# Anchor results summed on chip into ten packed tiles, with their scatter-additions between the anchor tiles and the routed tiles

### What is the reference?

```python
logits = x @ gate_weight.T
scores = jax.nn.sigmoid(logits)
...                                              # groups masked, six of 32 experts kept per token
tw = jnp.take_along_axis(scores, topidx, axis=-1)
tw = tw / (tw.sum(-1, keepdims=True) + 1e-20) * ROUTED_SCALE
...
routed = jnp.einsum('te,teh->th', cw, eo)        # six experts of hidden width 128 for each token
shared = jax.nn.silu(x @ shared_w_gate) * (x @ shared_w_up) @ shared_w_down
lg = topidx[:, 0] // (E // L)                    # one of 16 anchors for each token
ag = jnp.einsum('th,lhi->tli', x, anchor_w_gate) # anchors have hidden width 64
au = jnp.einsum('th,lhi->tli', x, anchor_w_up)
ao = jnp.einsum('tli,lih->tlh', jax.nn.silu(ag) * au, anchor_w_down)
anchor = jnp.einsum('tl,tlh->th', acw, ao)
out = routed + shared + ANCHOR_ALPHA * anchor
```

### What does the change do?

The rows of the 16 anchor lists are numbered in one sequence, packed without gaps into ten tiles of 128 rows. An anchor tile is the meeting of one list with one packed tile; there are at most 10 + 16 - 1 = 25 of them, and the program still runs 25. A tile's rows are loaded shifted, so that they lie on their partitions of the packed tile. VectorE adds the weighed result of each anchor tile, and the tokens of its rows, into the packed tile in an SBUF tensor `ring` (`accumulate`); ScalarE no longer weighs them. Once all 25 anchor tiles are accumulated, GpSimd issues ten scatter-additions from `ring`, and then one for each of the 87 routed tiles. So 97 stand where 112 stood. The table of the tiles, made once on VectorE, gets more columns; a row in DRAM is 290 values wide where it was 305; the first 32 tiles are unrolled, and a loop has twelve tiles in its body where it had four. Another DMA clears a part of the lists' padding.

The core of the diff:

```diff
-ROW = D + LISTS + 1
+ALPHA_COL, TOKEN_COL = D + EXPERTS, D + EXPERTS + 1
+ROW = TOKEN_COL + 1
...
-ANCHOR_TILES = (TOKENS + ANCHORS * (P - 1)) // P
+ANCHOR_PACKED = -(-TOKENS // P)
+ANCHOR_TILES = ANCHOR_PACKED + ANCHORS - 1
...
+RING = D + 1
+SUM_ROWS = NT * TP
+SPARE_ROW = SUM_ROWS + 16
+SUMS = SPARE_ROW + 2 * 96
...
+LEAD, BODY, TURNS = 32, 12, 6
+FIRST_ROUTED = ANCHOR_TILES
+ANCHOR_CHAIN = 0
...
+def adds_before(i):
+
+    return sum(not is_anchor(k) for k in range(i % CH, i, CH)) + (ANCHOR_PACKED if i % CH == ANCHOR_CHAIN else 0)
...
+def in_turn(fn, u, j):
+
+    return fn(u) if j is None else j * (fn(u + BODY) - fn(u)) + (2 * fn(u) - fn(u + BODY))
...
+            for i in range(LEAD):
+                body(i, i, None)
+            with eng.Fori(1, TURNS + 1) as j:
+                for q in range(BODY):
+                    body(BODY * j + (LEAD - BODY + q), LEAD + q, j)
+            for i in range(LEAD + BODY * TURNS, XT):
+                body(i, i, None)
...
+            for k, c in enumerate(LAST_CHAINS):
+                sp.wait_ge(added[c], 16 * adds_before(XT + c))
...
-            def add_rows(i, u, anchor):
-
+            def add_rows(i, u, j):
+
+                if is_anchor(u):
+                    return
                 c = u % CH
-                pool.wait_ge(Y_ok, i + 1)
+                pool.wait_ge(Y_ok, in_turn(routed_before, u, j) + 1)
                 pool.nop(nofuse=True)
                 pool.indirect_dma_start(sums_d[c], bass.IndirectOffsetOnAxis(ap=tok[:, c:c + 1], axis=0),
                                         Y[:, c, :], None, compute_op=ALU.add).then_inc(added[c], 16)
 
+            c = ANCHOR_CHAIN
+            pool.wait_ge(acc_ok, ANCHOR_TILES)
+            pool.wait_ge(tok_ok, 1)
+            for t in range(ANCHOR_PACKED):
+                pool.indirect_dma_start(sums_d[c], bass.IndirectOffsetOnAxis(ap=tok_anchor[:, t:t + 1], axis=0),
+                                        ring[:, t * RING:t * RING + D], None, compute_op=ALU.add).then_inc(added[c], 16)
             groups(pool, add_rows)
...
-                pe.matmul(B[6 + u % 2][:, 0:D], H[:, u % 2, :], W[:, bass.ds(e, size)][:, at:at + D],
+                n = ANCHOR_HIDDEN if anchor else HIDDEN
+                pe.matmul(B[6 + u % 2][:, 0:D], H[0:n, u % 2, :], W[0:n, bass.ds(e, size)][:, at:at + D],
...
+                if u > 0 and not is_anchor(u - 1):
+                    weigh(i - 1, u - 1, j)
+
+            def weigh(i, u, j):
+                c = u % CH
                 act.wait_ge(D_ps, i + 1)
                 act.wait_ge(meta_ok, i + 1)
-                if not isinstance(i, int) or i >= CH:
-                    act.wait_ge(added[u % 4], (i - u % 4) * (16 // CH))
-                act.copy(tok[:, u % 4:u % 4 + 1], tok_of[:, bass.ds(i, 1)])
-                act.activation(Y[:, u % 4, :], B[6 + u % 2][:, 0:D], ACT.Copy, scale=wcol[:, bass.ds(i, 1)]).then_inc(Y_ok, 1)
+                if adds_before(u) > 0:
+                    act.wait_ge(added[c], 16 * in_turn(adds_before, u, j))
+                act.copy(tok[:, c:c + 1], tok_of[:, bass.ds(i, 1)])
+                act.activation(Y[:, c, :], B[6 + u % 2][:, 0:D], ACT.Copy, scale=wcol[:, bass.ds(i, 1)]).then_inc(Y_ok, 1)
...
-            step(dve.tensor_scalar(cnt_i[:, :], counts, float(P - 1), None, ALU.add))
-            step(dve.tensor_scalar(cnt_i[:, :], cnt_i[:, :], 7, None, ALU.logical_shift_right))
-            step(dve.tensor_copy(tiles_of, cnt_i[:, :]))
-            dve.tensor_tensor_scan(ends[:, 0:EXPERTS], ones[:, 0:EXPERTS], tiles_of[:, 0:EXPERTS],
-                                   float(ANCHOR_TILES), ALU.mult, ALU.add)
-            step(dve.tensor_tensor_scan(ends[:, EXPERTS:LISTS], ones[:, 0:ANCHORS], tiles_of[:, EXPERTS:LISTS],
-                                        0.0, ALU.mult, ALU.add))
-            step(dve.tensor_tensor(starts, ends, tiles_of, ALU.subtract))
+            step(dve.tensor_scalar(cnt_i[:, 0, :], counts, float(P - 1), None, ALU.add))
+            step(dve.tensor_scalar(cnt_i[:, 0, :], cnt_i[:, 0, :], 7, 7, ALU.logical_shift_right, ALU.logical_shift_left))
+            dve.tensor_copy(mine[:, 0:E], cnt_i[:, 0, 0:E])
+            step(dve.tensor_copy(mine[:, E:LISTS], counts[:, E:LISTS]))
...
+            dve.tensor_tensor_scan(row_end[:, 0:E], ones[:, 0:E], mine[:, 0:E], 0.0, ALU.mult, ALU.add)
+            step(dve.tensor_tensor_scan(row_end[:, E:LISTS], ones[:, E:LISTS], mine[:, E:LISTS], 0.0, ALU.mult, ALU.add))
+            dve.tensor_scalar(cnt_i[:, 0, :], row_end, float(P - 1), None, ALU.add)
+            step(dve.tensor_tensor(row_start, row_end, mine, ALU.subtract))
...
+            step(dve.scalar_tensor_tensor(t_c, lead_c, number, used_c, ALU.add, ALU.mult))
+            dve.scalar_tensor_tensor(place_c, t_c, float(RING), of_anchor, ALU.mult, ALU.mult)
+            step(dve.scalar_tensor_tensor(lo_c, t_c, -float(P), start_c, ALU.mult, ALU.add))
...
+            step(dve.tensor_scalar(edges[:, :, :].rearrange("p a b -> p (a b)"), B[1][:, 0:2 * P], pcol, None, ALU.is_gt))
+            step(dve.tensor_tensor(valid[:, :], edges[:, 1, :], edges[:, 0, :], ALU.subtract))
...
+            def place_of(i):
+                return entry(mybir.EngineType.DVE, 3, i, (ANCHOR_PACKED - 1) * RING)
+
             def take_rows(i, v):
 
-                dyn = not isinstance(i, int)
+                at = entry(mybir.EngineType.DVE, 2, i, ALPHA_COL)
+                mask = valid[:, bass.ds(i, 1)]
+                if is_anchor(v):
+                    token = ring[:, bass.ds(place_of(i) + D, 1)]
                 dve.wait_ge(T_ps, i + 1)
-                if dyn or i >= 2:
+                if not isinstance(i, int) or i >= 2:
                     dve.wait_ge(U_ps, i - 1)
                 dve.tensor_copy(GT[:, v % 2, :, :].rearrange("p k s -> p (k s)"), B[v % 2][:, 0:D]).then_inc(gt_ok, 1)
-                at = entry(mybir.EngineType.DVE, 2, i, ROW - 1)
-                dve.tensor_tensor(wcol[:, bass.ds(i, 1)], G[:, v % 4, bass.ds(at, 1)], fresh[:, bass.ds(i, 1)], ALU.mult)
-                dve.tensor_copy(tok_of[:, bass.ds(i, 1)], G_i[:, v % 4, ROW - 1:ROW]).then_inc(meta_ok, 1)
-
-            def hidden(i, u, anchor):
+                dve.tensor_tensor(wcol[:, bass.ds(i, 1)], G[:, v % 4, bass.ds(at, 1)], mask, ALU.mult)
+                if is_anchor(v):
+                    if not isinstance(i, int) or i >= 1:
+                        dve.wait_ge(meta_ok, i)
+                    dve.scalar_tensor_tensor(token, G[:, v % 4, TOKEN_COL:ROW], mask, token, ALU.mult, ALU.add).then_inc(meta_ok, 1)
+                else:
+                    dve.tensor_copy(tok_of[:, bass.ds(i, 1)], G[:, v % 4, TOKEN_COL:ROW]).then_inc(meta_ok, 1)
+
+            def accumulate(i, v, j):
+
+                total = ring[:, bass.ds(place_of(i), D)]
+                dve.wait_ge(D_ps, i + 1)
+                dve.wait_ge(meta_ok, i + 1)
+                if anchors_before(v) > 0:
+                    dve.wait_ge(acc_ok, in_turn(anchors_before, v, j))
+                dve.scalar_tensor_tensor(total, B[6 + v % 2][:, 0:D], wcol[:, bass.ds(i, 1)], total,
+                                         ALU.mult, ALU.add).then_inc(acc_ok, 1)
+
+            def hidden(i, u, j):
                 dve.wait_ge(silu_ok, i + 1)
-                if anchor:
-                    if isinstance(i, int) and i < 2:
-
-                        dve.memset(H[ANCHOR_HIDDEN:P, u % 2, :], 0.0)
+                if is_anchor(u):
                     n = ANCHOR_HIDDEN
                     ups = B[2 + u % 2][n:2 * n, 0:P]
                 else:
                     n = HIDDEN
                     ups = B[2 + u % 2][:, P:2 * P]
                 dve.tensor_tensor(H[0:n, u % 2, :], S[0:n, u % 2, :], ups, ALU.mult).then_inc(H_ok, 1)
-                if not isinstance(i, int) or i + 2 < XT:
+                if is_anchor(u - 1):
+                    accumulate(i - 1, u - 1, j)
+                if j is None and i == ANCHOR_TILES:
+                    dve.wait_ge(meta_ok, ANCHOR_TILES)
+                    tokens = ring[:, :].rearrange("p (t r) -> p t r", r=RING)[:, :, D]
+                    step(dve.tensor_scalar(spare[:, 0, :], tokens, 0.0, spare_row, ALU.is_equal, ALU.mult))
+                    step(dve.tensor_tensor(spare[:, 1, :], spare[:, 0, :], tokens, ALU.add))
+                    dve.tensor_copy(tok_anchor[:, :], spare[:, 1, :]).then_inc(tok_ok, 1)
+                if j is not None or i + 2 < XT:
                     take_rows(i + 2, u + 2)
 
+            dve.wait_ge(ring_ok, 1)
             take_rows(0, 0)
             take_rows(1, 1)
             groups(dve, hidden)
```

More of the change, by code:

```diff
@@ L62, with is_anchor, anchors_before, routed_before @@
 DUMMY_ROW = LISTS * LIST_ROWS
-ROW = D + LISTS + 1
+ALPHA_COL, TOKEN_COL = D + EXPERTS, D + EXPERTS + 1
+ROW = TOKEN_COL + 1
 ROUTED_TILES = (TOKENS * TOPK + EXPERTS * (P - 1)) // P
-ANCHOR_TILES = (TOKENS + ANCHORS * (P - 1)) // P
+ANCHOR_PACKED = -(-TOKENS // P)
```

(151 more changed lines are left out.)

58 lines of the change are left out of this document (21 added, 37 removed).

### What did one profiled run look like?

The page is one execution under the profiler, slowest core; times in us unless marked ns, Lnnn a source line. Parts: engine busy times, 40 slices in busy tenths (PEclk is TensorE's granted clock), DMA queues, the critical chain, the costliest instruction groups (busy, mean ns, idle before and its releaser), DMA issues.

```text
span 452.5 us, 10186 instructions
## 1 busy us (share of the span) xinstructions
PE 359.7 (79%) x2502; PEld 298.9 (66%) x2503; DVE 254.0 (56%) x1082; ACT 203.1 (45%) x584; POOL 282.3 (62%) x200
## 2 busy tenths in 40 slices
PE   6999999899998868454987799889999989899000
PEld 4787878696776746332755688778788778787000
DVE  0565889787695758752355444545444444444055
ACT  1150352435343142100456667767666767667100
POOL 3000004878678386886688888888888888888600
PEclk9999999999997968765699999999999999999655
DMA  8999999633874135954789999999999999997888
GB/s 235 305 309 310 373 382 385 161 90 79 307 239 94 43 81 131 381 184 119 148 154 161 152 152 158 151 163 156 154 154 154 157 154 156 150 163 115 155 239 232
DMA packets 66078, 85.80 MB, mean 190 GB/s; under 512 B 16680, under 2 KB 60486, under 8 KB 65574
## 3 DMA queue, kind: packets, MB, share of 16 engines
q1 hardware_dynamic: 35510, 59.82, 42.4%
q0 software_dynamic: 29680, 24.95, 38.0%
q10 hardware_dynamic: 864, 0.73, 0.6%
HBM read 45.86 MB, written 39.47 MB: 189 GB/s over the span
## 4 chain that ended last, share of the span: by engine, by line
PE 25%; issue 19%; DMA 18%; ACT 12%; DVE 12%; POOL 6%; ACTq 5%; SPq 2%; POOLq 0%; DVEq 0%
DMA sums_d<-e_sb,tok 12%; ACT UPW L894 5%; PE B L435 5%; ACTq L276 3%; POOL rows_d L397 3%; PE B L470 3%; POOL sums_d L417 3%; PE B L539 3%; ACT e_sb L917 2%; PE B L553 2%; PE B L519 2%; DMA W<-sums_d 2%; DMA W<-in_wg 2%; PE B L746 1%; DMA rows_d<-xrow,slot 1%
## 5 line engine op out<-in xcount | busy, mean ns | idle before, releaser
L417 POOL DMA_INDIRECT sums_d<-e_sb,tok x112 | 173.3, 1548 | 36.5 <-issue 24.7
L397 POOL DMA_INDIRECT rows_d<-xrow,slot x77 | 104.8, 1361 | 107.8 <-issue 93.2
L734 PEld LDWEIGHTS B<-e_sb,UPW 128*128 128x128 f32 x796 | 107.0, 195 | 11.3 <-issue 4.8
L734 PE MATMUL B<-e_sb,UPW 128*128 128x128 f32 x796 | 110.8, 280 | 0.1
L746 PE MATMUL B<-W,e_sb 128*128 x224 | 75.0, 418 | 19.7 <-issue 11.5
L1377 DVE TENSOR_TENSOR e_sb<-e_sb,B 128x128 f32<-128x128 f32 (+1 forms) x112 | 32.2, 288 | 82.9 <-ACT e_sb L905 52.6
L894 ACT COPY UPW<-W 128x512 f32 (+1 forms) x112 | 63.1, 563 | 6.1 <-issue 6.1
L746 PEld LDWEIGHTS B<-W,e_sb 128*128 128x128 f32 x224 | 34.4, 194 | 33.3 <-issue 32.2
L722 PE MATMUL B<-ident,e_sb 128*128 128x128 f32 x224 | 45.0, 285 | 12.6 <-DMA e_sb<-rows_d 11.6
L1361 DVE COPY e_sb<-B 128x256 f32<-128x256 f32 x112 | 46.9, 419 | 10.9 <-PE B L722 10.1
L917 ACT ACTIVATE e_sb<-B,wcol 128x256 f32<-128x256 f32 x112 | 53.0, 473 | 0.0
(11 more groups left out here) (171 smaller groups left out, 439.6 us busy)
## 6 DMA issues: line engine op xcount, KB each, us to landing
e_sb<-rows_d SPq DMA_DIRECT2D x112, 152.5 KB
rows_d<-padrow SPq DMA_DIRECT2D x1, 7320.0 KB, 33.8
W<-in_wx SPq DMA_DIRECT2D x1, 6643.0 KB, 48.8
sums_d<-padrow SPq DMA_DIRECT2D x4, 1408.0 KB
W<-in_wx SPq DMA_DIRECT2D x10, 516.5 KB
W<-in_wx SPq DMA_DIRECT2D x1, 4576.0 KB
W<-in_pt SPq DMA_DIRECT2D x4, 666.0 KB, 7.0
W<-sums_d SPq DMA_DIRECT2D x2, 1232.0 KB, 9.6
```

The costliest lines, as they stand in the source:

```text
L397: pool.indirect_dma_start(rows_d, bass.IndirectOffsetOnAxis(ap=slot[0:n, t, j:j + 1], axis=0), xrow[0:n, t, :], None).then_inc(done, 16)
L417: pool.indirect_dma_start(sums_d[c], bass.IndirectOffsetOnAxis(ap=tok[:, c:c + 1], axis=0), Y[:, c, :], None, compute_op=ALU.add).then_inc ...
L734: mm = pe.matmul(B[2 + u % 2][:, m * P:(m + 1) * P], UPW[:, u % 2, at:at + P], GT[:, u % 2, k, :], start=k == 0, stop=k == KC - 1)
```

### What were the times without the change?

| | before |
|---|---|
| time, median of 3 | 451.97 us (451.87 to 456.68) |
| time of the profiled execution | 454.14 us |
| its span in the profile | 452.5 us |
| PE busy | 359.7 us (79%) |
| POOL (GpSimd) busy | 282.3 us (62%) |
| DVE (VectorE) busy | 254.0 us (56%) |
| ACT (ScalarE) busy | 203.1 us (45%) |
| mean DMA rate | 190 GB/s |

### Did it help?

Run time went up by 7.8%.

The changed kernel takes 490.2 us, median of ten (484.5 to 496.9), against 452.7 us: 37.5 us more, where 10 were forecast. Three of the ten, at 495.1 to 496.9 us, were slow executions, and the ratio leaves them out: the means are then 488.5 and 453.4 us, a ratio of 1.078, 95% interval 1.073 to 1.082. Its profiled execution took 489.3 us with a span of 487.5 us, against a span of 452.5 us.

A forecast was written before the change was run, and what follows sets the result against it. GpSimd's scatter-additions were taken to bound the stage: held until 258.7 us by the anchor tiles, 97 x 1.85 = 179.5 us end at 438.2, and with the 25 us tail the sum is 463 us. Predicted: 462 us, 453 to 469.

The forecast's parts named there:

- The direction: Whole kernel: slower, given a chance of 0.77; within 1% had 0.17, faster by over 1% 0.06.
- the bound: Stage of the list tiles: bound by GpSimd, with a floor of 1.85 us a scatter-addition.
- What bounds the stage: Stage of the list tiles: GpSimd's 97 scatter-additions at 1.85 us take 179.5 us; the tail of 25 us stays.
- GpSimd idles until the last anchor tile is accumulated: Anchor stage: GpSimd, done with row scatters at 217.3, waits; scatter-additions start from 258.7.
- The pace of the anchor tiles, 1.65 us: Anchor stage on VectorE: 1.07 us a tile, plus 0.48 accumulation and 0.1 table reads; nineteen more tiles take 31 us.
- the sum: Whole kernel: anchor tiles to 257.5, scatter-additions from 258.7 to 438.2, tail of 25 us; 11 us more, 463 us.
- the forecast mechanism: GpSimd: 15 scatter-additions less save 27.8 us, but all the others wait for the 25 anchor tiles; 11 us more.
- The accumulation doesn't hide: Anchor tiles on VectorE: accumulation out of PSUM counted in full, 0.48 us a tile, though part may hide behind waits.
- the 0.1 us for the table reads: Anchor tiles on VectorE: two more table reads a tile, put at 0.1 us.
- The other outcome: Anchor stage: accumulation hides, tiles keep 1.07 us, unrolled start saves a little; scatter-additions start at 246, time about 448 us.
- The longer table costs nothing: Table of the tiles, ready at 198.6 before the first gather at 205.9: free if it grows by less than 7 us.

### Why was the prediction wrong?

The direction and the bound were right, the size wasn't: 462 us were forecast, at most 469, and 490.2 were measured. The profiled executions are 35.0 us of span apart.

- **What bounds the stage: right.** GpSimd's scatter-additions set the end. With the change the 97 of them go without a pause, 1.86 us each, from 282.2 to the last start at 460.7, and the end follows 27 us behind, as before.
- **GpSimd idles until the last anchor tile is accumulated: right.** It put out nothing from 215.8 to 282.2.
- **The pace of the anchor tiles, 1.65 us: the step that failed.** It was worked out from two neighbouring anchor tiles of the kernel before at full clock, 1.07 us apart, and VectorE's added work, and so took full clock for granted. Measured were 2.73 us, so the additions began at 282.2 and not at 258.7. The cause is the line of the diff that has the anchors' down product read 64 rows instead of 128; the prediction left it out of the sum. The anchor stage begins at a granted clock of 0.5, and with 64-row products between the 128-row ones TensorE never got the clock back in the 64 us from 212 to 276, though its records show it busy throughout. With only that line undone (and the upper half of `H` zeroed, as in the kernel before) the clock rose to 1.0, the tiles came 1.66 us apart, the additions began at 260.5, and the kernel took 467.4 us: some 22 of the 35 us (21.7 by the start of the additions).
- **It takes both, 64-row products and an entry at half clock.** The kernel before with 64-row products alone took 450.7 us, as by luck its clock rose with the first of them. With its first tiles broken up by memsets of VectorE as well it took 479.1 us at clock 0.5, and with those memsets and 128 rows 457.8 us, at 1.0 soon after them. The changed kernel with filler matmuls on TensorE at the entry held 1.0 on 64 rows and took 468.3 us; one of its six executions took 490.8 us.
- **The rest, some 13 us, is the forecast mechanism.** With 128 rows the last scatter-addition starts at 439.0 instead of 425.6: the series begins 42.8 us later (260.5 against 217.7) and is 29.4 us shorter. By the medians of the two kernels, measured side by side, it is 17 us (467.4 against 450.5). The sum, 463 us, was in effect for this case.
- **The accumulation doesn't hide: as the sum had it, at full clock.** There TensorE waits 0.30 us a tile for VectorE, and the 1.66 us measured are the sum's 1.65. Two of its readings were loose all the same. VectorE was nearly all busy only around the two tiles read; from 224 to 256 it worked 16.65 of 32 us. And no row stood behind the 0.1 us for the table reads: VectorE is idle for 0.21 us a tile ahead of its copy, and no run shows how much of that the reads are. At half clock the accumulation doesn't matter: shrunk to one column and moved back, it left the time at 491.8 us.
- **The other outcome, an accumulation that hides and a time of about 448 us, didn't come.** Its own start of the additions, 246, would have given some 450 us by the same sum.
- **The longer table costs nothing: right.** The table's last columns were done at 199.4 us (198.6 before), and the first gather, which waits for a scatter of rows, started at 204.4 (205.9 before).

How 64-row products slow the stream at a given clock shows in the weight loads. In the kernel before, at clock 0.5, a tile took 2.73 us with the 64-row product and 2.13 with the 128-row one; at 1.0 it took 1.49 and 1.10. With 64 rows the weight load of the down product and that of the next up product each start only with their own matmuls. The Trainium skill, "TensorEngine Tiling (Array Packing)", Key Properties, says that a change of the tiling mode drains TensorE. The trace agrees with that, if the 64-row product runs in another mode, which no row says: no weight load runs for 0.33 us ahead of each 64-row product and for 0.65 us ahead of the next 128-row one, at half clock. With 128 rows throughout, at half clock, the loads run ahead of the products without these pauses.

Not settled: whether these pauses or the smaller number of rows kept the clock down. No run had the one without the other. The Trainium skill, "TensorE: Matmul & The Clock Gate", Part 1, says that "the default state is throttled, and activity releases the throttle". The rise behind 128-row products agrees; that records without a gap are not enough (their ends are modelled) is shown by the 64 us at 0.5.

### What carries over to other kernels?

Read the granted clock beside the busy share, and price a stage at the clock that it will have at its entry, not at the clock of the rows one happens to read. A matmul on fewer rows, put between full ones, was no saving here: in the kernel before it cost TensorE 0.4 us a tile at full clock and 0.6 at half, and where the stage was entered at half clock it kept the clock there. In the changed kernel at full clock the cost was hidden, as VectorE set the pace either way (1.67 us a tile with 64 rows, 1.66 with 128). Work taken off the bounding engine pays only by what that engine doesn't then spend waiting: 15 scatter-additions less were 29 us, and the wait for the anchor tiles took 43 us even at full clock.

### What did the runs show of the hardware?

A stream of matmuls on TensorE can look wholly busy (64.00 us of 64.00) and still be held at a granted clock of 0.50 the whole time. Once such a stream has 1.00, as in the changed kernel with filler matmuls at the entry, it holds it for 40 us (216 to 256). Which of the two levels the 64-row stage got was settled by its first few microseconds in the traces: with TensorE's run unbroken from 209.60 up to the end of the first 64-row product (the kernel before on 64 rows), or with fillers, it had 1.00; with a gather's wait of 1.51 us just ahead (the changed kernel), or with memsets that held up the first tiles, 0.50. With 128-row products a stage at 0.50 got 1.00 back within a few microseconds, behind a wait of 1.85 us for a gather as well as behind the memsets.
